# Cross-attention and a mixture of experts: the order of work re-listed on all five engines

## The edit

The five lists are written in another order, and some of TensorE's 529 units get another bank. No list gains or loses a unit, and no unit goes to another engine; the functions that carry the units out are the same. Units move by up to 8 places in TensorE's list, 9 in ScalarE's, 12 in VectorE's, 6 in GpSimd's and 7 in SyncE's.

```diff
 PE_ORDER = """
-Ka:0.0@1 XT:0.0@4 XT:0.1@5 Ka:0.1@2 XT:0.2@6 XT:0.3@3 Kb:0.0@1 Kb:0.1@2 Qa:0.0@6 Qb:0.0@6 Qa:0.1@4 B:0.0@0
+Ka:0.0@1 XT:0.0@3 Ka:0.1@5 XT:0.1@7 Kb:0.0@1 XT:0.2@3 XT:0.3@2 Kb:0.1@5 Qa:0.0@0 Qb:0.0@0 Qa:0.1@6 B:0.0@0
...
-PV:2.12@6 S:2.30@2 PV:2.13@6 MT:3.0@1 S:2.31@4 B:3.8@0 PV:2.14@6 S:3.0@4 OP:2.0@7 B:3.9@0 S:3.1@4 PV:2.15@6
-S:3.2@4 B:3.10@0 OP:2.1@4 DEN:2.3@5 B:3.11@0 OP:2.2@5 PV:3.0@6 B:3.12@0 PO:2.0@7 PO:2.1@4 B:3.13@0 PO:2.2@5
-OP:2.3@7 S:3.3@0 S:3.4@2 PO:2.3@7 S:3.5@0 S:3.6@4 PV:3.1@6 S:3.7@0 S:3.8@2 PV:3.2@6 PV:3.3@6 B:3.14@0 S:3.9@4
+PV:2.12@6 S:2.30@0 MT:3.0@3 S:2.31@4 B:3.8@0 PV:2.13@6 PV:2.14@6 S:3.0@4 B:3.9@0 OP:2.0@7 S:3.1@4 PV:2.15@6
+S:3.2@4 B:3.10@0 OP:2.1@4 DEN:2.3@5 B:3.11@0 OP:2.2@5 PV:3.0@6 B:3.12@0 PO:2.0@7 PO:2.1@4 PO:2.2@5 B:3.13@0
+OP:2.3@4 S:3.3@0 S:3.4@2 PO:2.3@4 S:3.5@0 S:3.6@2 S:3.7@0 S:3.8@4 PV:3.1@6 B:3.14@0 PV:3.2@6 PV:3.3@6 S:3.9@4
...
-GT:3.0@7 W1a:3.2@0 GB:3.0@4 GB:3.1@3 GB:3.2@2 GB:3.3@5 W1b:3.2@0 W1a:3.3@7 W1b:3.3@7 W2a:3.0@0 W2a:3.1@1
-W2a:3.2@3 W2b:3.0@0 W2b:3.1@1 W2b:3.2@3 W2a:3.3@4 W2b:3.3@4
+W1b:3.1@6 W2b:2.3@0 GT:3.0@7 W1a:3.2@6 GB:3.0@7 GB:3.1@4 GB:3.2@3 GB:3.3@2 W1b:3.2@6 W1a:3.3@7 W1b:3.3@7
+W2a:3.0@5 W2a:3.1@0 W2a:3.2@2 W2a:3.3@3 W2b:3.0@5 W2b:3.1@0 W2b:3.2@2 W2b:3.3@3
 """
 DVE_ORDER = """
...
-SUM:2.15 MX:3.10 SCd:2.3 MX:3.11 MX:3.12 X1:2.0 X1:2.1 MX:3.13 S2:2.0 S2:2.1 X1:2.2 M2:2.0 X1:2.3 S2:2.2
-S2:2.3 M2:2.1 SUM:3.1 MX:3.14 SUM:3.2 MX:3.15 NG:3.1 SUM:3.3 SUM:3.5 SCd:3.0 SUM:3.6 GA:2.0 SUM:3.7 SUM:3.9
+SUM:2.15 MX:3.10 SCd:2.3 MX:3.11 MX:3.12 X1:2.0 X1:2.1 MX:3.13 S2:2.0 S2:2.1 M2:2.0 X1:2.2 X1:2.3 S2:2.2 S2:2.3
+M2:2.1 SUM:3.1 MX:3.14 SUM:3.2 MX:3.15 SUM:3.3 NG:3.1 SUM:3.5 SCd:3.0 SUM:3.6 SUM:3.7 GA:2.0 SUM:3.9 SCd:3.1
...
 """
 SP_ORDER = """
-LK:0.0 LX:0.0 LX:0.1 LX:0.2 LB:0.0 LX:0.3 LC:0.0 LC:0.1 LK:0.1 LC:0.2 LS:0.0 LI:0.0 LQ:0.0 LK:0.2 LC:0.3 LQ:0.1
-LQ:0.2 LQ:0.3 LV:0.0 LX:1.0 LK:0.3 LO:0.0 SKK:0.0 L1:0.0 SKQ:0.0 LC:1.0 LR:0.0 L2:0.0 SKK:0.1 LC:2.0 RD:0.0
+LC:0.0 LX:0.0 LX:0.1 LX:0.2 LX:0.3 LI:0.0 LK:0.0 LC:0.1 LC:0.2 LK:0.1 LB:0.0 LK:0.2 LQ:0.0 LC:0.3 LQ:0.1 LK:0.3
+LQ:0.2 LS:0.0 LV:0.0 LO:0.0 SKK:0.0 LQ:0.3 LC:1.0 LX:1.0 LR:0.0 L1:0.0 SKQ:0.0 L2:0.0 RD:0.0 SKK:0.1 SKQ:0.1
...
 """
```

More of the change, by code:

```diff
@@ new lines @@
+Qa:0.2@4 Qb:0.1@6 B:0.1@0 Ka:0.2@7 Qb:0.2@4 B:0.2@0 Kb:0.2@7 Va:0.0@6 B:0.3@0 Vb:0.0@6 Va:0.1@5 B:0.4@0 Ka:0.3@6
+Kb:0.3@6 B:0.5@0 Va:0.2@4 Va:0.3@7 B:0.6@0 Vb:0.1@5 Vb:0.2@4 B:0.7@0 Vb:0.3@7 BO:0.0@5 B:0.8@0 Qa:0.3@4 Qb:0.3@4
+B:0.9@0 Ka:1.0@6 Va:1.0@5 B:0.10@0 MT:0.0@7 Kb:1.0@6 Vb:1.0@5 B:0.11@0 Va:1.1@4 Vb:1.1@4 B:0.12@0 Va:1.2@7
+Vb:1.2@7 S:0.0@4 B:0.13@0 Ka:1.1@7 Kb:1.1@7 B:0.14@0 Va:1.3@4 Ka:1.2@5 XT:1.0@6 B:0.15@0 XT:1.1@7 Kb:1.2@5
+Vb:1.3@4 S:0.1@0 S:0.2@2 Ka:1.3@4 S:0.3@0 S:0.4@6 XT:1.2@5 Kb:1.3@4 S:0.5@2 PV:0.0@6 XT:1.3@7 S:0.6@0 S:0.7@4
@@ new lines @@
+S:0.8@2 PV:0.1@6 MT:0.1@0 PV:0.2@6 S:0.9@4 S:0.10@0 PV:0.3@6 S:0.11@2 PV:0.4@4 S:0.12@0 S:0.13@2 S:0.14@6
+DEN:0.0@5 S:0.15@0 PV:0.5@4 PV:0.6@4 S:0.16@2 S:0.17@0 PV:0.7@4 S:0.18@6 S:0.19@0 DEN:0.1@3 S:0.20@6 Qa:1.0@2
+PV:0.8@5 S:0.21@6 Qb:1.0@2 Qa:1.1@4 S:0.22@0 S:0.23@2 Qb:1.1@4 S:0.24@6 PV:0.9@5 B:1.0@0 S:0.25@6 PV:0.10@5
+PV:0.11@5 DEN:0.2@7 S:0.26@0 S:0.27@4 PV:0.12@7 B:1.1@0 Qa:1.2@6 S:0.28@4 Qb:1.2@6 S:0.29@0 Va:2.0@4 S:0.30@0
+S:0.31@2 PV:0.13@7 PV:0.14@7 PV:0.15@7 B:1.2@0 Vb:2.0@4 Va:2.1@5 DEN:0.3@4 B:1.3@0 Qa:1.3@7 Qb:1.3@7 Vb:2.1@5
@@ new lines @@
+B:1.4@0 OP:0.0@4 PO:0.0@4 B:1.5@0 OP:0.1@6 PO:0.1@6 OP:0.2@4 B:1.6@0 PO:0.2@4 OP:0.3@7 B:1.7@0 Va:2.2@6 PO:0.3@7
+Vb:2.2@6 Va:2.3@5 B:1.8@0 MT:1.0@7 T:0.0@6 Vb:2.3@5 Ka:2.0@6 B:1.9@0 Kb:2.0@6 T:0.1@4 T:0.2@7 B:1.10@0 Ka:2.1@5
+Kb:2.1@5 B:1.11@0 T:0.3@6 Ka:2.2@7 Kb:2.2@7 S:1.0@0 W1a:0.0@3 LG:0.0@4 S:1.1@0 W1a:0.1@6 W1b:0.0@3 W1b:0.1@6
+GT:0.0@2 W1a:0.2@4 GB:0.0@0 W1b:0.2@4 B:1.12@0 GB:0.1@7 W1a:0.3@6 W1b:0.3@6 GB:0.2@7 GB:0.3@5 B:1.13@0 W2a:0.0@4
+S:1.2@6 W2a:0.1@5 B:1.14@0 W2b:0.0@4 W2b:0.1@5 B:1.15@0 S:1.3@6 W2a:0.2@5 W2b:0.2@5 PV:1.0@6 S:1.4@0 S:1.5@4
@@ new lines @@
+W2a:0.3@2 S:1.6@0 S:1.7@4 W2b:0.3@2 Ka:2.3@7 S:1.8@0 Kb:2.3@7 S:1.9@2 PV:1.1@6 S:1.10@0 MT:1.1@4 DEN:1.0@5
+PV:1.2@6 PV:1.3@6 S:1.11@2 PV:1.4@7 S:1.12@2 S:1.13@0 PV:1.5@7 S:1.14@4 S:1.15@2 S:1.16@4 S:1.17@0 PV:1.6@7
+S:1.18@4 S:1.19@0 PV:1.7@7 S:1.20@4 S:1.21@2 PV:1.8@0 PV:1.9@0 S:1.22@4 S:1.23@2 S:1.24@6 DEN:1.1@1 S:1.25@4
+PV:1.10@0 S:1.26@6 S:1.27@2 S:1.28@4 Ka:3.0@7 Kb:3.0@7 S:1.29@4 XT:2.0@6 XT:2.1@2 PV:1.11@0 XT:2.2@1 PV:1.12@6
+PV:1.13@6 S:1.30@2 XT:2.3@0 DEN:1.2@5 PV:1.14@6 S:1.31@0 Qa:2.0@3 Qb:2.0@3 Qa:2.1@4 Qa:2.2@5 DEN:1.3@1 Qb:2.1@4
@@ new lines @@
+B:2.0@0 PV:1.15@6 Qb:2.2@5 B:2.1@0 Qa:2.3@6 Qb:2.3@6 B:2.2@0 OP:1.0@4 PO:1.0@4 B:2.3@0 OP:1.1@5 PO:1.1@5
+Va:3.0@4 B:2.4@0 OP:1.2@5 PO:1.2@5 OP:1.3@7 B:2.5@0 Vb:3.0@4 PO:1.3@7 Va:3.1@6 Vb:3.1@6 B:2.6@0 T:1.0@4 Va:3.2@5
+Vb:3.2@5 B:2.7@0 T:1.1@7 Ka:3.1@4 T:1.2@5 B:2.8@0 MT:2.0@6 T:1.3@7 Kb:3.1@4 Va:3.3@5 B:2.9@0 LG:1.0@7 Vb:3.3@5
+S:2.0@0 S:2.1@2 W1a:1.0@7 S:2.2@0 W1b:1.0@7 GT:1.0@5 B:2.10@0 W1a:1.1@6 W1b:1.1@6 B:2.11@0 GB:1.0@5 GB:1.1@7
+W1a:1.2@6 W1b:1.2@6 GB:1.2@5 B:2.12@0 W1a:1.3@7 W1b:1.3@7 GB:1.3@4 B:2.13@0 W2a:1.0@7 S:2.3@4 W2a:1.1@6 B:2.14@0
@@ L55 @@
+W2b:1.0@7 W2b:1.1@6 B:2.15@0 W2a:1.2@4 W2b:1.2@4 S:2.4@6 S:2.5@0 PV:2.0@2 PV:2.1@2 XT:3.0@0 S:2.6@4 W2a:1.3@1
+S:2.7@4 W2b:1.3@1 S:2.8@4 PV:2.2@2 PV:2.3@2 S:2.9@0 S:2.10@6 XT:3.1@4 S:2.11@2 XT:3.2@5 MT:2.1@1 S:2.12@6
+DEN:2.0@0 PV:2.4@4 S:2.13@6 PV:2.5@4 XT:3.3@2 S:2.14@0 S:2.15@6 PV:2.6@4 S:2.16@0 S:2.17@2 S:2.18@6 PV:2.7@4
+S:2.19@0 S:2.20@2 PV:2.8@7 S:2.21@0 DEN:2.1@5 S:2.22@2 S:2.23@0 PV:2.9@7 S:2.24@2 Qa:3.0@6 S:2.25@0 S:2.26@4
 Qb:3.0@6 S:2.27@4 B:3.0@0 PV:2.10@7 Qa:3.1@4 B:3.1@0 PV:2.11@7 DEN:2.2@6 Ka:3.2@7 B:3.2@0 Qb:3.1@4 Kb:3.2@7
@@ L56 @@
 B:3.3@0 Qa:3.2@6 Qb:3.2@6 B:3.4@0 Ka:3.3@7 B:3.5@0 Kb:3.3@7 S:2.28@4 B:3.6@0 Qa:3.3@4 S:2.29@6 B:3.7@0 Qb:3.3@4
-PV:2.12@6 S:2.30@2 PV:2.13@6 MT:3.0@1 S:2.31@4 B:3.8@0 PV:2.14@6 S:3.0@4 OP:2.0@7 B:3.9@0 S:3.1@4 PV:2.15@6
-S:3.2@4 B:3.10@0 OP:2.1@4 DEN:2.3@5 B:3.11@0 OP:2.2@5 PV:3.0@6 B:3.12@0 PO:2.0@7 PO:2.1@4 B:3.13@0 PO:2.2@5
-OP:2.3@7 S:3.3@0 S:3.4@2 PO:2.3@7 S:3.5@0 S:3.6@4 PV:3.1@6 S:3.7@0 S:3.8@2 PV:3.2@6 PV:3.3@6 B:3.14@0 S:3.9@4
-S:3.10@6 S:3.11@4 T:2.0@7 B:3.15@0 T:2.1@5 PV:3.4@4 S:3.12@6 PV:3.5@4 MT:3.1@5 S:3.13@0 T:2.2@7 T:2.3@6 S:3.14@2
@@ L61 @@
[L61 to L65, removed]
@@ L66 @@
-T:3.2@2 W2b:2.0@7 T:3.3@1 W2b:2.1@0 W2b:2.2@5 LG:3.0@3 W2b:2.3@6 W1a:3.0@2 W1b:3.0@2 W1a:3.1@4 W1b:3.1@4
-GT:3.0@7 W1a:3.2@0 GB:3.0@4 GB:3.1@3 GB:3.2@2 GB:3.3@5 W1b:3.2@0 W1a:3.3@7 W1b:3.3@7 W2a:3.0@0 W2a:3.1@1
-W2a:3.2@3 W2b:3.0@0 W2b:3.1@1 W2b:3.2@3 W2a:3.3@4 W2b:3.3@4
+PV:2.12@6 S:2.30@0 MT:3.0@3 S:2.31@4 B:3.8@0 PV:2.13@6 PV:2.14@6 S:3.0@4 B:3.9@0 OP:2.0@7 S:3.1@4 PV:2.15@6
+S:3.2@4 B:3.10@0 OP:2.1@4 DEN:2.3@5 B:3.11@0 OP:2.2@5 PV:3.0@6 B:3.12@0 PO:2.0@7 PO:2.1@4 PO:2.2@5 B:3.13@0
+OP:2.3@4 S:3.3@0 S:3.4@2 PO:2.3@4 S:3.5@0 S:3.6@2 S:3.7@0 S:3.8@4 PV:3.1@6 B:3.14@0 PV:3.2@6 PV:3.3@6 S:3.9@4
@@ new lines @@
+S:3.10@6 S:3.11@4 B:3.15@0 T:2.0@7 PV:3.4@4 S:3.12@6 T:2.1@5 S:3.13@6 T:2.2@2 S:3.14@0 PV:3.5@4 MT:3.1@3
+DEN:3.0@7 T:2.3@5 S:3.15@0 PV:3.6@4 S:3.16@6 S:3.17@2 S:3.18@0 PV:3.7@4 PV:3.8@6 S:3.19@0 S:3.20@2 LG:2.0@5
+W1a:2.0@7 S:3.21@4 S:3.22@0 PV:3.9@6 S:3.23@2 S:3.24@4 DEN:3.1@0 PV:3.10@6 PV:3.11@6 S:3.25@0 S:3.26@4 S:3.27@2
+W1b:2.0@7 GT:2.0@5 PV:3.12@1 S:3.28@4 S:3.29@2 W1a:2.1@6 W1b:2.1@6 S:3.30@2 DEN:3.2@0 PV:3.13@1 GB:2.0@5
+GB:2.1@0 GB:2.2@7 GB:2.3@6 W1a:2.2@4 S:3.31@2 W1b:2.2@4 PV:3.14@1 PV:3.15@1 OP:3.0@5 DEN:3.3@0 OP:3.1@4
@@ L69 @@
+W2a:2.0@2 OP:3.2@7 PO:3.0@5 PO:3.1@4 PO:3.2@7 OP:3.3@5 PO:3.3@5 W2a:2.1@3 W1a:2.3@1 W1b:2.3@1 T:3.0@7 T:3.1@5
+W2a:2.2@4 W2a:2.3@0 T:3.2@1 W2b:2.0@2 T:3.3@6 W2b:2.1@3 W2b:2.2@4 LG:3.0@5 W1a:3.0@3 W1a:3.1@6 W1b:3.0@3
+W1b:3.1@6 W2b:2.3@0 GT:3.0@7 W1a:3.2@6 GB:3.0@7 GB:3.1@4 GB:3.2@3 GB:3.3@2 W1b:3.2@6 W1a:3.3@7 W1b:3.3@7
+W2a:3.0@5 W2a:3.1@0 W2a:3.2@2 W2a:3.3@3 W2b:3.0@5 W2b:3.1@0 W2b:3.2@2 W2b:3.3@3
 """
 ACT_ORDER = """
-PKh:0.0 CTh:0.0 CTh:0.1 PKh:0.1 PKs:0.1 CTh:0.2 NM:0.0 PQh:0.0 NM:0.1 NM:0.2 CTh:0.3 NM:0.3 XTh:0.0 PQh:0.1
@@ L72 @@
[L72 to L91, removed]
@@ L92 @@
-EX:3.11 TH:2.0 TC:2.0 TH:2.1 TC:2.1 N2:2.2 EX:3.12 N2:2.3 MR:3.1 EX:3.13 TH:2.2 TC:2.2 TC:2.3 TH:2.3 EX:3.14
-EX:3.15 EX:3.16 EX:3.17 EX:3.18 EX:3.19 EX:3.20 EX:3.21 CO:3.1 OH:3.0 GE:2.0 EX:3.22 EX:3.23 EX:3.24 EX:3.25
-EX:3.26 EX:3.27 LU:2.0 LU:2.1 GC:2.0 CO:3.2 OH:3.1 EX:3.28 OH:3.2 EX:3.29 EX:3.30 EX:3.31 GH:2.0 GH:2.1 LU:2.2
-CO:3.3 GH:2.2 OH:3.3 N2:3.0 N2:3.1 LU:2.3 GH:2.3 N2:3.2 TH:3.0 TH:3.1 N2:3.3 TH:3.2 EC:2.0 TH:3.3 EC:2.1 GE:3.0
-EC:2.2 LU:3.0 GC:3.0 LU:3.1 GH:3.0 EC:2.3 GH:3.1 LU:3.2 LU:3.3 GH:3.2 GH:3.3
+CTh:0.0 PKh:0.0 CTh:0.1 CTh:0.2 PKh:0.1 NM:0.0 PKs:0.1 NM:0.1 NM:0.2 CTh:0.3 XTh:0.0 PQh:0.0 PKh:0.2 XTh:0.1
@@ new lines @@
+NM:0.3 PKs:0.2 XTh:0.2 XTh:0.3 PQh:0.1 Kh:0.0 PQh:0.2 PQs:0.1 PQs:0.2 Qh:0.0 WVh:0.0 Kh:0.1 WVs:0.0 PKh:0.3
+SM:0.0 Qh:0.1 WOh:0.0 PKs:0.3 Qh:0.2 WOs:0.0 Kh:0.2 Vc:0.0 Kh:0.3 Vc:0.1 PQh:0.3 Vc:0.2 PQs:0.3 CTh:1.0 CTh:1.1
+Vc:0.3 CTh:1.2 CTh:1.3 Qh:0.3 W1h:0.0 Vc:1.0 MR:0.0 Vc:1.1 W1s:0.0 Kh:1.0 Vc:1.2 W2h:0.0 EX:0.0 Kh:1.1 NM:1.0
```

(2 more changed lines are left out.)

79 lines of the change are left out of this document (49 added, 30 removed).

## What the kernel has to compute

```python
# x: (32, 512, 512) f32, ctx: the same shape; 16 heads of 32; 8 experts of rank 64, top 2
x = x + attention(layernorm(x), ctx, ctx)      # q = LN(x) Wq' + bq, k, v from ctx; softmax(q k' / sqrt(32)) v; Wo, bo
xf = layernorm(x)
logits = xf @ Wg.T + bg
gates, idx = top_k(logits, 2); gates = softmax(gates)
h = gelu(einsum('nd,erd->enr', xf, W1))
eout = 2.0 * einsum('enr,edr->ned', h, W2)
x = x + sum(gates * eout[idx])
```

## Where the time went without the edit

| what | before |
|---|---|
| three timed runs, us | 484.05, 488.2, 491.5 (median 488.2) |
| the profiled execution, its own time / span of its slowest core, us | 484.15 / 482.4 |
| spans of the 8 cores, us | 477.1 to 482.4 |
| TensorE busy, us | 450.6 (93%) |
| VectorE busy, us | 392.7 (81%) |
| ScalarE busy, us | 288.4 (60%) |
| GpSimd busy, us | 209.4 (43%) |

### One profiled run, no edit

One profiled execution on the slowest core, in us unless ns is written; L12 is line 12 of the kernel. 1 busy time (PEld: TensorE's weight loads), 2 busy tenths in 40 slices (PEclk: granted clock), 3 DMA queues, 4 the chain that ended last, 5 costly groups with the idle time before them and its releaser, 6 DMA issues.

```text
span 482.4 us, 7389 instructions; the slowest of 8 cores (477.1 to 482.4 us)
## 1 busy us (share of the span) xinstructions
PE 450.6 (93%) x2676; PEld 174.7 (36%) x2676; DVE 392.7 (81%) x428; ACT 288.4 (60%) x396; POOL 209.4 (43%) x213
## 2 busy tenths in 40 slices
...
DMA packets 30307, 32.43 MB, mean 67 GB/s; under 512 B 5424, under 2 KB 21936, under 8 KB 30272
## 3 DMA queue, kind: packets, MB, share of 16 engines
...
...
## 4 chain that ended last, share of the span: by engine, by line
PE 65%; DVE 17%; issue 5%; ACT 4%; DMA 4%; SPq 2%; POOL 2%; DVEq 0%; ACTq 0%; POOLq 0%
PE banks L892 14%; PE banks L893 13%; PE banks L894 13%; PE banks L1027 8%; PE banks L1017 8%; DVE shared L832 7%; DVE maxima L816 6%; PE banks L996 3%; DMA lower_tri<-lower 2%; ACT shared L634 2%; PE banks L1035 2%; PE banks L958 2%; PE banks L1050 2%; SPq L378 2%; DMA x_buf<-x 1%
## 5 line engine op out<-in xcount | busy, mean ns | idle before, releaser
L816 DVE TENSOR_REDUCE maxima<-banks 128x4 f32<-128x2048 f32 x64 | 146.4, 2287 | 19.2 <-PE banks L996 18.5
L634 ACT ACTIVATE shared<-banks 128x1024 f32<-128x1024 f32 x128 | 125.5, 1025 | 39.5 <-PE banks L1017 38.3
L832 DVE TENSOR_TENSOR shared<-shared 128x2048 f32<-128x2048 f32 x48 | 115.6, 2414 | 3.9 <-PE banks L1027 2.3
L1017 PE MATMUL banks<-q_stack,k_stack 97*128 97x512 f16 x256 | 69.4, 381 | 2.9 <-ACT shared L634 0.9
L1027 PE MATMUL banks<-shared,v_buf 128*32 128x512 f32 x512 | 65.6, 603 | 0.3 <-ACT shared L634 0.3
L492 POOL TENSOR_TENSOR o_buf<-den_blocks,o_buf 128x512 f32<-128x512 f32 x16 | 30.2, 1888 | 57.7 <-DVE den_blocks L845 56.3
L496 POOL TENSOR_TENSOR o_lo<-o_buf,o_hi 128x512 f16<-128x512 f32 x16 | 25.0, 1565 | 55.3 <-ACT o_hi L649 55.3
L454 POOL TENSOR_TENSOR ln_tmp<-ln_tmp,minus_half 128x2 f32<-128x2 f32 (+1 forms) x36 | 20.9, 581 | 48.1 <-DVE ln_tmp L718 46.1
L1017 PEld LDWEIGHTS banks<-q_stack,k_stack 97*128 97x128 f16 x256 | 20.3, 97 | 54.7 <-ACT shared L634 25.6
L892 PE MATMUL banks<-ctxT_hi,wk_hi 128*128 128x512 f16 x64 | 25.4, 396 | 14.1 <-DVE ctxT_lo L796 14.0
L996 PE MATMUL banks<-k_buf,q_buf 32*128 32x512 f16 x256 | 26.4, 390 | 6.2 <-DVE maxima L816 5.6
...
## 6 DMA issues: line engine op xcount, KB each, us to landing
...
```

The source lines that it names most:

```text
L634: act.activation(probs(s)[:, 2 * pr:2 * pr + 2, :], banks[:, bank:bank + 2, :], ACT.Exp, scale=EXP_SCALE).then_inc(exp_done.sem, 1)
L816: dve.tensor_reduce(maxima[:, HT * g:HT * g + HT, qt], banks[:, bank:bank + HT, :], AX_X, ALU.max)\
L832: dve.tensor_tensor(probs(TT * g), probs(TT * g), probs(n), ALU.add).then_inc(sum_s.sem, 1)
L1017: last = pe.matmul(banks[:, bank + j, :], k_stack[0:STACK + 1, h, P * kt:P * kt + P], q_stack[0:STACK + 1, h, :], start=True, stop=True)
```

## Measured

New time over old: 1.0049, so close to no change.

The kernel after takes 487.3 us (median of 20 runs, 486.1 to 489.9), the kernel before 485.2 us (median of 20 runs). The ratio is 1.0049, 95% interval 1.0033 to 1.0065: a small but certain loss of some 2.4 us. Runs in which one die was disturbed are left out of every ratio.

What follows compares the result with a forecast made beforehand. The prediction took TensorE, busy for 450.6 of 482.4 us, to bound the kernel. Gains of 0.5 + 0.5 + 1 us, some 2 us off a typical 484 to 488 us, were given as 485.5 us, range 480 to 491.

Steps and rivals of the forecast that it cites:

- the sum given for it: Whole kernel: gains of 0.5 + 0.5 + 1 us, so some 2 us off a typical time of 484 to 488 us.
- what can be won is TensorE's idle time: Whole kernel: matmuls and busy time of 450.6 us stay, so only TensorE's 31.8 us of idle time can be won.
- all the rest of the span is missing under 2 us: Outside the four places with idle time, TensorE was said to be idle for under 2 us in all.
- the four places with idle time: TensorE idle: 14.0 us at the start, 2.2 between 36 and 60, 10.5 between 300 and 420, 3.2 at the end.
- 0 to 1 us: Start of the kernel: gain expected, as almost the same bytes still come ahead of the second context tile.
- the one wait of 14.0 us: Start: TensorE's wait before the first weights and context can be multiplied, ended by VectorE's second half of the context split.
- the 2.2 us of idle time between 36 and 60 us: Early stretch: listed as one of four places where TensorE is idle.
- return or cost about 2 us: Between 300 and 420 us: VectorE has about 4.5 us of slack; its moved reductions and additions can win or lose that.
- about 1 us of the 3.2: End: the fourth first-half W2 product, run earlier, can cover a late activation tile and win that much idle time.
- The way to the faster side: Interleaving takes 6 us out of 300 to 420 and 4 us out of the start, about 477 us; chance 0.09.
- nearly full stretches do not suggest: Middle: slower by over 2% would need a new wait of 10 us there, held unlikely; chance 0.05.

## Review

### Why the prediction was wrong

The forecast was no change that matters, 485.5 us with a small gain of about 2 us; measured were 487.3 us and a loss of 0.5%, interval 0.3 to 0.7%. The time lay within the range and the change within 2%, but the sign was wrong, and the range was met in part by luck: a start that gained more than was forecast paid for some of the loss. The 485.5 also doesn't follow from the sum given for it: 484 to 488 us less 2 is 482 to 486, with 484 at its centre.

**The main cause.** The new order of the lists between about 85 and 336 us, in which three batch elements' softmaxes are woven with projections and experts, takes 5.3 us more for the same 1527 matmuls. Put alone into the old kernel it made the stretch 256.1 us instead of 250.8 on all eight cores, and the kernel 1.3% slower; with the old order put back there, the new kernel's stretch fell to 250.8 us again and the kernel became 0.6% faster than before. The new start alone gained 0.4%, the new end alone 0.4%. On core 0, whose granted clock is at 1.00 from 85 us on in both kernels, the three parts add up: the matmul at about 85 us comes 1.6 us earlier, 5.3 us are lost from there to 336 us, 1.2 are won behind that, and the span is 480.2 us where it was 477.8. On the slowest core of the new kernel a dip of the clock took 2.2 us more in the middle (258.3 us); the old kernel's slowest core has dips in other places, so the times of both hold some of that.

**The step that failed: "what can be won is TensorE's idle time" and "all the rest of the span is missing under 2 us".** The prediction took 450.6 us of busy TensorE as fixed work and looked only at the four places with idle time. Busy time isn't fixed work. An f16 matmul of 512 columns is recorded as busy for some 0.38 us, but in an unbroken stream the next one starts 0.22 us after it; a wait of up to 0.16 us leaves no idle time at all, and a longer one is shortened by that much. In the new kernel TensorE's busy time in the middle rose from 249.0 to 252.9 us with the same matmuls, while its idle time rose from 1.8 to 3.2. The loss went where the profile shows nothing idle. This is also what the Trainium skill says on its page "Perfetto Trace Analysis", section "Identifying the Most-Contended Engine": since matmuls are pipelined, their busy time is no good measure of how near the engine is to its limit, and it names the busy share of weight loads, beside the share of peak arithmetic, in its place. The trace agrees: with 2% more time for the same work the share of matmuls in the middle fell only from 99.3% to 98.8%, that of weight loads from 37.6% (94.25 of 250.81 us) to 36.2% (92.59 of 256.07).

A real wait in the middle of the new kernel, core 0, by the timeline (start, length, engine, line, idle before and who ended it): four score matmuls begin 1.49 us after three of the same kind (the view cuts off the one before), which alone would take 0.65.

```profile
205.83 0.81 PE L1017 MATMUL banks<-q_stack,k_stack 97*128 97x512 f16 x3
207.32 1.04 PE L1017 MATMUL banks<-q_stack,k_stack 97*128 97x512 f16 x4 [0.68 <-ACT shared L634]
208.29 1.07 PE L1027 MATMUL banks<-shared,v_buf 128*32 128x512 f32 x8
209.29 0.61 PE L1017 MATMUL banks<-q_stack,k_stack 97*128 97x512 f16 x2
210.07 0.61 PE L1017 MATMUL banks<-q_stack,k_stack 97*128 97x512 f16 x2 [0.18 <-ACT shared L634]
```

The first wait is 0.85 us by the start times and 0.68 by the idle column; the second 0.35 and 0.18. The new list has the score units `S:1.14` to `S:1.17` in a row here; the old one puts a PV product (two times four f32 matmuls) behind every two of them, and the stream has no gap:

```profile
205.06 1.06 PE L1027 MATMUL banks<-shared,v_buf 128*32 128x512 f32 x8
206.06 1.04 PE L1017 MATMUL banks<-q_stack,k_stack 97*128 97x512 f16 x4
207.02 1.06 PE L1027 MATMUL banks<-shared,v_buf 128*32 128x512 f32 x8
208.02 1.04 PE L1017 MATMUL banks<-q_stack,k_stack 97*128 97x512 f16 x4
```

**What the 5.3 us are made of.** From the start times of all matmuls of the middle, with the shortest step seen between two kinds of unit as the fixed step and all above it as waiting: waits grew from 4.0 to 7.7 us, and fixed steps from 86.2 to 87.8 us, since the new list has more changes of kind (41 runs of f32 products, not 36, at about 0.2 us a run, are 1.0 of that). Ahead of the score units alone the waits grew from 0.8 to 3.6 us. ScalarE's side of the first softmax (82 to 130 us) shows the weave: its exp waited 3.4 us, six times, for scores in the old order,

```profile
ACT shared L634 <- PE banks L1017: 3.4, 6, 0.7
```

and 7.3 us, nine times, in the new one (over the whole of 85 to 345 us the two differ less, 17.7 and 19.5 us), while elsewhere TensorE waited for the exp:

```profile
ACT shared L634 <- PE banks L1017: 7.3, 9, 2.0
```

That the exp has a part in it, a third to half, was shown by leaving half of the exp out: the new order then took 1.8 us less, the old one 0.9 more, and the gap between them fell from 5.3 to 2.5 us (3.4 on two cores). The waits ahead of the score units were then 2.0 us in the old order and 1.7 in the new. Two other candidates were tried. Other PSUM banks in the same order gave back at most 0.3 us. Fewer runs of f32 products, 33 instead of 41, cost 5.1 us more: 1.5 by a slip of that edit, and more since the waits of score units for the exp grew from three, 1.2 us, to nine, 3.8 us. That the remaining 2.5 us are mostly the changes of kind (1.6 us by the steps) and short waits for other engines is worked out from start times and was not shown by a run of its own. The Trainium skill, on its page "TensorEngine Tiling (Array Packing)", section "Key Properties", says that a change of tiling mode drains TensorE. The trace agrees as far as it goes: into a PV product (128x32 tiles, f32) the step is 0.31 us and out of it 0.52, and between a score unit and a maximum unit (32x128 tiles, f16) 0.31 or 0.32, against 0.22 between full-array matmuls. So the step into another tiling is longer without f32 too; how the 0.52 divides between tiling and f32 no run here shows.

**The start, "0 to 1 us".** Mis-sized. The first matmul came 0.5 us earlier (median of the cores, 13.3 to 12.8 us), within the forecast, but the new start alone made the kernel about 2 us faster (ratio 0.9956, interval 0.9924 to 0.9989). The prediction looked only at the one wait of 14.0 us, not at the order behind it; the 2.2 us of idle time between 36 and 60 us it listed and then gave no term in its sum. On the slowest core of the new kernel that stretch has none.

**Between 300 and 420 us, "return or cost about 2 us".** Held: idle time there went from 10.5 to 9.2 us, and the stretch behind 336 us from 138.2 to 137.0 us on core 0. TensorE's two waits for VectorE's sum there, 1.9 us, are gone, and some of it is lost again to the exp. A second gain there was not in the prediction: in the old kernel four cores ran 3.4 us of this stretch, from 386 to 388 us on, at the 1.2 GHz level, which cost them 1.0 us, and in the new one none did.

**The end, "about 1 us of the 3.2".** Missed: the idle time at the end is 3.2 us in both kernels, and the step misread where it lies. In the old kernel, core 1, span 482.4 us, it all comes behind TensorE's last matmul:

```profile
478.80 0.38 PE L894 MATMUL banks<-w_hi,shared 128*128 128x512 f16 x1
479.21 0.69 DVE L884 SCALAR_TENSOR_TENSOR ctx_buf<-banks,ctx_buf 128x512 f32<-128x512 f32 x1 [1.90 <-PE banks L894]
```

What is left is VectorE's last addition and the store of its result, which no order of the W2 products can cover.

**The rivals.** The way to the faster side named the right stretch for a gain but none for the loss. For slower, the prediction argued that "nearly full stretches do not suggest" a new wait. Full stretches were exactly where the loss was.
